# Attention and experts in one kernel: two bursts of weights times values moved together to chunk 2 of the next group

**Trace summary.** How to read it: one execution, slowest core, us unless ns; L and a number is a source line. 1 busy time by engine, 2 the same in 40 slices (tenths; PEclk the granted TensorE clock), 3 DMA queues, 4 the chain that set the end, 5 groups by cost and what they waited for, 6 DMA issues and landing times. The chain is left out here.

```text
span 473.9 us, 11202 instructions
## 1 busy us (share of the span) xinstructions
PE 398.4 (84%) x3872; PEld 234.2 (49%) x3872; DVE 302.2 (64%) x494; ACT 280.7 (59%) x692; POOL 245.2 (52%) x370
## 2 busy tenths in 40 slices
PE   3755789788888884999999899898899889899884
PEld 2444633243344341999999644344444444444322
DVE  3556298977377766255555477787778668778401
ACT  3521145557366763666666675777667657667662
POOL 6431005448578866122232358678597586653221
PEclk9765559799599997799999999999999999999987
DMA  9999003546327424122222143442253243100000
GB/s 173 261 332 256 18 9 129 154 119 195 100 100 206 137 80 118 39 69 76 67 66 66 35 92 102 141 113 94 94 145 109 81 108 80 41 9 3 24 1 24
DMA packets 45342, 48.14 MB, mean 102 GB/s; under 512 B 7394, under 2 KB 39427, under 8 KB 45171
## 3 DMA queue, kind: packets, MB, share of 16 engines
q1 hardware_dynamic: 41424, 40.41, 30.8%
q0 software_dynamic: 3296, 6.76, 4.6%
q10 hardware_dynamic: 578, 0.40, 0.3%
HBM read 25.39 MB, written 21.89 MB: 100 GB/s over the span
## 5 line engine op out<-in xcount | busy, mean ns | idle before, releaser
L570 ACT ACTIVATE probs<-ps 128x512 f32<-128x512 f32 (+2 forms) x384 | 190.3, 527 | 107.0 <-PE ps L1162 104.0
L723 DVE TENSOR_REDUCE mx<-ps 128x2 f32<-128x1024 f32 (+2 forms) x192 | 196.6, 1045 | 77.1 <-PE ps L1014 70.4
L1162 PE MATMUL ps<-stack 61*128 61x128 bf16 (+3 forms) x512 | 123.8, 310 | 22.0 <-ACT probs L570 21.0
L917 POOL TENSOR_SCALAR_AFFINE_SELECT probs<-probs 128x512 f32<-128x512 f32 x128 | 80.9, 638 | 93.3 <-ACT probs L570 91.1
L1007 PE MATMUL ps<-stack 59*128 59x256 bf16 (+3 forms) x512 | 100.6, 317 | 5.1 <-DVE mx L723 5.1
L1136 PE MATMUL ps<-probs,vt 128*18 128x512 f32 (+3 forms) x1024 | 97.2, 453 | 7.2 <-POOL probs L917 7.0
L1162 PEld LDWEIGHTS ps<-stack 61*128 61x128 bf16 x512 | 35.7, 94 | 122.9 <-ACT probs L570 83.5
L1014 PE MATMUL ps<-tri,swap_b 64*128 64x64 bf16 (+1 forms) x384 | 70.4, 205 | 0.0
L1014 PE MATMUL ps<-tri,cbf 64*128 64x64 bf16 (+1 forms) x384 | 64.8, 205 | 0.0
L899 POOL DMA_DIRECT2D ys_sorted<-yst x39 | 21.1, 540 | 61.8 <-DVE yst L775 61.5
L545 ACT ACTIVATE hid<-ps,wcur 128x128 f32<-128x128 f32 x156 | 44.6, 374 | 0.5 <-PE ps L1094 0.5
(11 more groups left out here) (119 smaller groups left out, 398.0 us busy)
## 6 DMA issues: line engine op xcount, KB each, us to landing
stack<-qk_parts SPq DMA_DIRECT2D x64, 192.0 KB, 4.1
qk_parts<-qkp SPq DMA_DIRECT2D x16, 384.0 KB
qk_parts<-qkp SPq DMA_DIRECT2D x16, 256.0 KB
wall<-L_ffn_w SPq DMA_DIRECT2D x16, 256.0 KB, 3.0
xs_sorted<-probs SPq DMA_DIRECT2D x1, 2496.0 KB, 9.8
xst<-xs_sorted SPq DMA_DIRECT2D x39, 64.0 KB, 1.8
ys_sorted<-yst POOLq DMA_DIRECT2D x39, 64.0 KB, 2.1
xt<-L_attn_x SPq DMA_DIRECT2D x8, 256.0 KB, 6.7
```

The source lines that it names most:

```text
L570: act.activation(p[:, e, slots[0]:slots[0] + ns], ps[:, ST_BANK[c % 2], 0:ns * w].rearrange("p (s w) -> p s w", s=ns), ACT.Exp).then_inc(e ...
L723: dve.tensor_reduce(mx[:, n % 2, :, slots[0]:slots[0] + k, tb], src, AX_X, ALU.max, negate=True).then_inc(mx_done, 1)
L917: pool.affine_select(out=p, in_=p, compare_op=ALU.is_ge, fill=0.0, base=0, pattern=[[0, G], [1, P]], channel_multiplier=-1).then_inc(p_mas ...
L1162: last = pe.matmul(ps[:, ST_BANK[c % 2], i * w:(i + 1) * w], stack[at:at + N_STACK, b % 2, 1, 2 * g + s, P * sb_:P * (sb_ + 1)], stack[at: ...
```

**Starting point.**

| | us |
|---|---|
| median of 3 runs | 478.19 |
| lowest to highest | 477.37 to 479.95 |
| the profiled execution | 475.5 |
| its span in the profile | 473.9 |
| TensorE matmuls busy | 398.4 (84%) |
| VectorE busy | 302.2 (64%) |
| ScalarE busy | 280.7 (59%) |
| GpSimd busy | 245.2 (52%) |

**Task.**

```python
def reference(x, w_attn, b_attn, w_proj, b_proj, w1, b1, w2, b2, wr, br):   # x: (8, 512, 128), f32
    xn = layernorm(x)
    # attention: 16 heads of 8
    q, k, v = split_heads(xn @ w_attn + b_attn)
    scores = einsum('bhtd,bhsd->bhts', q, k) / sqrt(8) + slopes * key_position
    attn = softmax(where(causal, scores, -inf))
    y = einsum('bhts,bhsd->bhtd', attn, v)
    attn_out = merge_heads(y) @ w_proj + b_proj
    # eight experts, each token goes to its first, times the gate p1 / (p1 + p2)
    probs = softmax(xn @ wr + br)
    ffn_out = gate * (gelu(xn @ w1[e] + b1[e]) @ w2[e] + b2[e])     # e = argmax(probs)
    return x + attn_out + ffn_out
```

**Patch.** In groups 1 to 31 the burst of key block 2 of the group before stood behind the product of chunk 1, and that of block 3 behind the product of chunk 3. Now both stand at chunk 2, one behind the other: behind the product of chunk 2 and its score unit, and ahead of the guard's product. Block 0 and block 1 stay where they were. After the last group the order of the work is the same as before.

```diff
                 if c % 2 == 0 and n + LEAD < GROUPS:
                     score_unit(n + LEAD, c // 2)
-                if c == 1 and 0 < n <= GROUPS:
+                if c == 2 and 0 < n <= GROUPS:
                     weigh(n - 1, 2)
-                if c == 3 and 0 < n <= GROUPS:
                     weigh(n - 1, 3)
                 if c == 7 and n < GROUPS:
                     weigh(n, 0)
```

**Outcome.** New time over old: 1.032, so slower.

The changed kernel takes 492.87 us (median of 10 runs, 488.53 to 497.31), beside 476.46 us for the kernel before on the same chips (10 runs, 473.78 to 479.95). The ratio is 1.032, with a 95% interval of 1.028 to 1.036. It is slower by about 15 to 16 us (16.4 us by the medians, 15.2 us by the ratio).

The account below looks back on a forecast made before the run. TensorE was taken as short over a steady group, exchanging two PSUM banks with ScalarE. 31 groups x 0.7 us = 22 us on top of 478 gave a forecast of 499 us, 8 times in 10 between 490 and 508.

Parts of the forecast that it names:

- the wait ahead of chunk 2 would open: TensorE, with nothing ahead of chunk 2 in program order, stands from 307.59 to about 308.1, some 0.5 us.
- chunk 3 would come 0.9 us later: Chunk 3's product waits for both bursts, 0.56 + 0.35 = 0.9 us later than 308.90; its exponential at about 310.2.
- a saved change-over: On TensorE, the work removed is nothing; joining the bursts saves at most a tenth of a us between them.
- a group would grow by 0.5 us where another product fills chunk 4 and by 0.9 us where none does: Chunk 5 needs chunk 3's late exponential; growth 0.5 us if TensorE has another product at chunk 4, else up to 0.9.
- all 31 groups would pay the same: The change acts in 31 groups, each taken at 0.7 us longer: 22 us in all.
- the fast rival: The 0.5 us wait is given back at later ScalarE waits, joined bursts save tenths: 476 us; faster 0.05, within 0.5% 0.05.

**Why the prediction was right in direction and main mechanism, wrong in two steps, and too high by a third.**

The prediction was 499 us (490 to 508), from a sum of 31 groups at 0.7 us, 22 us in all, on top of 478 us (which gives 500; it said 499). Measured were 492.87 us, 15 to 16 us slower. The time lies near the lower end of the range, because the growth of a group came out below 0.7 us nearly everywhere.

**The main cause, as the runs show it.** In each of 31 groups the two bursts of weights times values now stand between the products of chunks 2 and 3. Chunk 3's product leads to its exponential on ScalarE, and chunk 5's product waits for that. Before, no burst stood on this chain: block 2's filled the 0.56 us in which TensorE would have waited for chunk 0's exponential, and block 3's ran while ScalarE worked on chunk 3. In a fourth group of a batch row, in the trace of the kernel after, the joined pair holds TensorE for 0.66 us (314.82 to 315.48), chunk 3 comes 0.63 us later, chunk 5 waits 0.46 us, and the group is 0.63 us longer. With block 3's burst alone at chunk 2, no wait opened ahead of chunk 2, the burst took 0.23 us there and the group grew by 0.22 us (484.09 us in all). With both bursts behind chunk 3, the same wait stood ahead of chunk 2, but chunk 3 was on time, and the same kind of group grew by 0.23 us only, others by up to 0.41 us (487.91 us in all). With both behind chunk 1 nothing waited ahead of chunk 2, but the pair was 0.22 us longer than the wait it stood in, and the group grew by 0.22 us (486.67 us in all).

**That the wait ahead of chunk 2 would open: right.** About 0.5 us was forecast from the exponential's end; it is 0.40 to 0.47 us in the groups read. TensorE does not run what is ready behind a product that waits: GpSimd's last masks of the group before ended at 313.51 us, and TensorE stood idle until 314.22 us with the bursts behind chunk 2 in its program. The Trainium skill, in "PSUM — Partial Sum Buffer", section "Engine vs sequencer instructions", says that matmuls start and complete in program order; the trace agrees, with these 0.47 us.

**That chunk 3 would come 0.9 us later: right in kind, wrong in size.** The prediction added the two bursts as they stood apart, 0.56 + 0.35 us. Together, ahead of the guard, they hold TensorE for 0.66 us. The forecast of at most a tenth for a saved change-over was too small: 0.25 us are saved. About 0.12 us of it is block 2's, whose products take 0.44 us when block 3's follow and 0.56 us when a score product follows; about as much is block 3's, which holds the engine for 0.35 us ahead of a score product and for 0.23 us ahead of the guard's.

**That a group would grow by 0.5 us where another product fills chunk 4 and by 0.9 us where none does: wrong.** Behind the experts' stage the growth is 0.57 to 0.64 us in the first, second and fourth group of each batch row, filled or not. The reason is that the filling products (L981, L1207) wait for the guard's copy, which ScalarE makes behind the exponential of chunk 3; so they are as late as chunk 5, and wait 0.60 and 0.69 us. The third groups differ among themselves: group 26 grew by 0.57 us, groups 14 and 18 by 0.40 us, group 22 not at all. In all of them TensorE already waited 0.23 and 0.31 us at chunks 6 and 7 before, and those waits shrink to 0.19 and 0.29 us, which gives back 0.06 us. In group 14 the burst of block 0 had also waited 0.11 us for its mask before (the mask ended at 302.64 us, the burst began at 302.70 us), and after it did not; and chunk 5 was 0.57 us later there, not 0.63, as chunk 2 came 0.08 us earlier. In group 22 a further wait for a mask shrank from 0.64 to 0.24 us.

**That all 31 groups would pay the same: wrong.** Six groups ahead of the experts' stage that can be compared at full clock grew by 0.30 us in the mean. There TensorE had waited for the masks of GpSimd, which in groups 3 to 10 also scatters rows; since the bursts now come later, most of these waits are gone. The line of the bursts in the page before and in the page after (busy, mean ns, then the idle time ahead of them and who ended most of it):

```profile
L1136 PE MATMUL ps<-probs,vt 128*18 128x512 f32 (+3 forms) x1024 | 97.2, 453 | 7.2 <-POOL probs L917 7.0
L1136 PE MATMUL ps<-probs,vt 128*18 128x512 f32 (+3 forms) x1024 | 96.7, 476 | 1.9 <-POOL probs L917 1.9
```

The sum by what was measured is 21 groups x 0.56 + 10 x 0.30 = about 15 us, near the measured loss. That the fast rival (all given back later in the group, 476 us) would not come was right: in most groups nothing of the delay is given back behind chunk 5, and where something is, it is by shorter waits for an exponential (0.06 us) or for a mask.

**What the traces add and this sum leaves out.** The profiled executions differ by 22 us in span, more than the medians. Most of the rest stands where the granted clock was lower: the last group was 4.3 us longer than before, the one ahead of it 1.7 us, and group 11 was 2.9 us longer at a mean clock of 0.74, while in a second trace of the changed kernel, at full clock, it was 0.2 us longer. TensorE ran the stretch from the start of the last group at a mean of 0.83 of full speed before and of 0.58 after, and that stretch took 17.8 and 22.1 us. The last two stretches of the trace after (start and end, length, TensorE busy with its count, mean granted clock, share of the DMA engines, GB/s):

```profile
462.30:473.90 11.60, 8.77 (x57) 0.70 0.00 1
473.90:496.00 22.10, 13.60 (x84) 0.58 0.04 13
```

and before:

```profile
446.20:456.10 9.90, 8.17 (x57) 0.83 0.01 1
456.10:473.90 17.80, 10.18 (x84) 0.83 0.05 16
```

At the end of the run the clock falls to its lower level (1.2 GHz of 2.4) in both. With both bursts at chunk 1 or at chunk 3 the last stretch took 21.2 and 21.9 us, with block 3 alone at chunk 2 it took 17.9 us. How much of this stands in the medians isn't settled, because the clock of the unprofiled executions isn't known by stretch. If the 4 to 5 us of the end stood in most of them, the sum of 15 us and the clock together would come out above the measured loss; so the agreement of that sum is no proof that it is complete. One more run stays open: with the guard's product ahead of the joined bursts at chunk 2 instead of behind them, the kernel took 500.24 us beside 493.00 us for the change on the same chip, and of these 7 us the traces show 1.6 us.

**What to carry to other kernels.**

When two engines hand buffers back and forth, each stretch in which one waits for the other is a slot, and filler work belongs in it, in program order and up to its width: here 0.56 us ahead of chunk 2, and in a fourth group some 0.55 us behind chunk 3, where the pair of 0.78 us cost 0.23 us. To price a move of filler work, follow the chain of handed buffers (product, exponential, next product of that bank), and count only the work that lands on it; an idle row that opens in the trace shows where the work left, and the loss is where it went. Also look at which other waits hang on the delayed step: here a copy behind it held up the products that should have filled the gap.

**What the runs showed of the hardware that was not expected.**

- Bursts of f32 products with 18 columns each, to four different groups of output rows, lose less time when joined: blocks 2 and 3 took 0.78 us as a pair ahead of a score product, where apart they took 0.56 + 0.35 us.
- What follows a burst goes with how long it holds TensorE: the same four products of block 3 took 0.23 us ahead of the guard's product and 0.35 us ahead of a score product, and the joined pair 0.66 us and 0.78 us. The pair took 0.78 us both behind chunk 1 and behind chunk 3, each time with a score product next. In the kernel with the guard's product ahead of the joined pair, the guard's product started at 315.50 us and the burst at 315.51 us, and the pair then held TensorE until 316.31 us: guard and pair together took 0.81 us in either order, so the tenth moves and isn't saved. Why a score product behind a burst costs it, the traces do not show. Their rows show one thing in which the neighbours differ: the burst and the guard's product have 128 contraction rows and at most 32 output rows (128*18, 128*32), the score product has 61 and 128.
